# A two-layer graph network with routed experts on one core: the list of slots built on TensorE, and the second-layer bias added per block

**Profile.** How to read it: one execution, slowest core, us unless ns; L and a number is a source line. 1 busy time by engine, 2 the same in 40 slices (tenths; PEclk the granted TensorE clock), 3 DMA queues, 4 the chain that set the end, 5 groups by cost and what they waited for, 6 DMA issues and landing times. The chain is left out here.

```text
span 2438.2 us, 29083 instructions
## 1 busy us (share of the span) xinstructions
PE 2120.5 (87%) x8808; PEld 1251.0 (51%) x8809; DVE 1400.6 (57%) x3974; ACT 767.4 (31%) x1872; POOL 776.3 (32%) x862
## 2 busy tenths in 40 slices
PE   8988889989989889999879898699999875999992
PEld 4344444444444444444334453488888543777771
DVE  5883277886877878879754054378878531100002
ACT  2023122332332323323321220277777310222220
POOL 0000076666667666667710000011111003111113
PEclk9998999999999999999989898899999975999996
DMA  4012199999999999999960081634522132232434
GB/s 144 5 65 91 61 374 369 344 359 382 338 366 370 347 362 361 368 358 387 401 231 0 16 264 60 187 102 123 146 85 76 36 117 82 104 107 103 172 108 135
DMA packets 149312, 494.26 MB, mean 203 GB/s; under 512 B 21428, under 2 KB 22100, under 8 KB 149072
## 3 DMA queue, kind: packets, MB, share of 16 engines
q0 software_dynamic: 100720, 358.29, 39.7%
q1 hardware_dynamic: 48480, 134.63, 16.6%
HBM read 452.91 MB, written 39.94 MB: 202 GB/s over the span
## 5 line engine op out<-in xcount | busy, mean ns | idle before, releaser
L542 POOL DMA_INDIRECT m_ring<-in_table,m_rows_at x640 | 643.9, 1006 | 323.0 <-PE m_acc L787 156.5
L787 PE MATMUL m_acc<-m_ring,m_diag 128*128 128x512 f32 x1280 | 605.3, 626 | 88.0 <-ACT m_diag L709 86.6
L787 PEld LDWEIGHTS m_acc<-m_ring,m_diag 128*128 128x128 f32 x1280 | 248.9, 199 | 414.8 <-issue 272.7
L602 DVE CUSTOM_DVE_ANT_0 m_ring<-m_ring,m_coming,m_part 128x512 f32<-128x512 f32 x640 | 441.1, 750 | 31.9 <-DMA m_ring<-in_table,m_rows_at 21.8
L709 ACT ACTIVATE m_diag<-ident,m_inner 128x128 f32<-128x128 f32 x640 | 218.7, 394 | 102.8 <-DVE m_inner L602 102.1
L1816 PEld LDWEIGHTS e_psU<-e_rowsT,x_w 128*128 128x128 f32 x1472 | 170.6, 195 | 14.0 <-issue 14.0
L1816 PE MATMUL e_psU<-e_rowsT,x_w 128*128 128x128 f32 x1472 | 171.1, 278 | 2.7 <-DMA x_w<-in_we 1.6
L686 ACT ACTIVATE m_qz<-m_psQ,m_bq 128x128 f32<-128x128 f32 x80 | 29.2, 366 | 455.7 <-PE m_psQ L763 455.6
L1326 DVE TENSOR_TENSOR a_pT<-a_psT,a_pT 128x512 fp32r<-128x512 f32 (+1 forms) x240 | 140.1, 599 | 40.2 <-ACT a_pT L1361 38.0
L1825 PE MATMUL e_psY<-x_w,e_hT 128*128 128x512 f32 x368 | 161.7, 593 | 0.0
L1361 ACT ACTIVATE a_pT<-a_psT 128x512 fp32r<-128x512 f32 (+1 forms) x240 | 122.6, 528 | 97.0 <-PE a_psT L1260 97.0
(11 more groups left out here) (316 smaller groups left out, 2752.4 us busy)
## 6 DMA issues: line engine op xcount, KB each, us to landing
x_w<-in_we SPq DMA_DIRECT2D x16, 2048.0 KB, 11.2
xnT<-edge_log_counts SPq DMA_DIRECT2D x40, 640.0 KB, 4.0
m_ring<-in_table,m_rows_at POOLq DMA_INDIRECT x640, 6.2
qk_parts<-p_parts SPq DMA_DIRECT2D x32, 320.0 KB, 4.3
a_k<-qk_parts SPq DMA_DIRECT2D x32, 320.0 KB, 9.5
edge_shares<-shareT SPq DMA_DIRECT2D x10, 640.0 KB, 3.0
m_share<-edge_shares SPq DMA_DIRECT2D x10, 640.0 KB, 7.2
edge_log_counts<-p_log_cnt SPq DMA_DIRECT2D x10, 640.0 KB, 6.1
```

Of the source, the lines that this page charges most:

```text
L542: pool.indirect_dma_start(ring[:, slot, :], None, ins["table"], bass.IndirectOffsetOnAxis(rows_at[:, h, k:k + 1], 0)).then_inc(s_land[slot ...
L602: dve.tensor_tensor_reduce(ring[:, slot, 0:D], ring[:, slot, 0:D], coming[:, t % 2, :], part[:, b, k:k + 1], 0.0, ALU.mult, ALU.add, inner ...
L787: pe.matmul(acc[:, :], diag[:, h % 2 * TOPK + k, :], ring[:, nth % RING, D:2 * D], start=h + k == 0, stop=h * TOPK + k == HEADS * TOPK - 1 ...
```

**Timings so far.**

| | before |
|---|---|
| time, median of 3 runs | 2433.98 us (2432.14 to 2443.15) |
| span of the profiled execution | 2438.2 us |
| PE busy | 2120.5 us (87%) |
| DVE busy | 1400.6 us (57%) |
| POOL busy | 776.3 us (32%) |
| ACT busy | 767.4 us (31%) |
| first block of rows turned on TensorE | from 2054.36 us |
| blocks of the experts | 23, first PSUM copy at 2074.2 us, last at 2394.0 us |

**Reference program.**

```python
def _L1_ffn_ref(x, gw1, gb1, gw2, gb2, we1, be1, we2, be2):   # x: 1250 x 512, 8 experts, hidden 1024
    xf = x.reshape(-1, d)
    gate_logits = jax.nn.relu(xf @ gw1 + gb1) @ gw2 + gb2
    gate_weights = jax.nn.softmax(gate_logits, axis=-1)
    top_w, top_idx = jax.lax.top_k(gate_weights, TOP_K)       # TOP_K = 2
    top_w = jax.nn.softmax(top_w, axis=-1)
    combine = jnp.zeros((T, E), dtype=xf.dtype)
    combine = combine.at[jnp.arange(T)[:, None], top_idx].add(top_w)
    out = jnp.zeros_like(xf)
    for e in range(E):
        h = jax.nn.gelu(xf @ we1[e] + be1[e], approximate=False)
        y = h @ we2[e] + be2[e]
        out = out + combine[:, e:e + 1] * y
    return out.reshape(b, s, d)

def reference(...):
    xn = _layernorm(x)
    x = x + _L0_gnn_ref(xn, ...) + _L0_mix_ref(xn, ...)       # graph mean, linear attention
    x = x + _L0_ffn_ref(_layernorm(x), ...)                   # product-key memory
    xn = _layernorm(x)
    x = x + _L1_gnn_ref(xn, ...) + _L1_mix_ref(xn, ...)       # edge attention, token mix
    x = x + _L1_ffn_ref(_layernorm(x), ...)                   # the experts: what the diff touches
    return x
```

**Change tried.** The list is no longer built in memory. VectorE splits each slot number into block and lane, and compares them with running numbers: one mask over the 27 blocks, multiplied by the row number (less NP - 1), and one over the 128 lanes. Twenty matmuls of lane mask by block mask, summed in one PSUM tile, give `slots` after NP - 1 is added back, so that empty slots hold NP - 1. The bias no longer goes to the residual rows through a transposed combine matrix; `be2` is loaded into all 128 partitions (2 MB in SBUF), and each block's copy out of PSUM becomes an add of its expert's row. For that VectorE loops over the experts and their blocks. SyncE issues the loads ahead without waiting for GpSimd's constants.

```diff
-        row_id, spare = sb("row_id", [P, NT], U32), sb("spare", [P, BLOCKS], U32)
-        combT = sb("combT", [EXP, NT, P])
-        psG, psL, psC, psB = ps("psG", [P, 2, D]), ps("psL", [P, 3, NT, EXP]), ps("psC", [EXP, 3, D]), ps("psB", [P, 2, D])
...
         @block.sync
         def _(sp):
-            sp.wait_ge(s["iota"], 7)
-            sp.dma_start(c.slot_list.rearrange("(p b) a -> p (b a)", p=P), spare[:, :]).then_inc(s["list0"], 16)
-            sp.wait_ge(s["blank"], 1)
             for dst, src in ahead:
                 sp.dma_start(dst, src).then_inc(s["ahead"], 16)
+            sp.wait_ge(s["blank"], 1)
             for i in range(FEWEST, BLOCKS):
                 sp.dma_start(c.slot_rows[i * P:(i + 1) * P, :], blank[:, :]).then_inc(s["blanked"], 16)
             sp.wait_ge(s["blanked"], 16 * (BLOCKS - FEWEST))
-            sp.wait_ge(s["listed"], 16 * CHOICES * NT)
-            sp.dma_start(slots[:, 0:BLOCKS], c.slot_list.rearrange("(b p) a -> p (b a)", p=P), allow_slow_non_contiguous=True).then_inc(s["slots"], 16)
-            sp.wait_ge(s["slots"], 16)
             sp.wait_ge(s["ahead"], 16 * len(ahead))
         @block.gpsimd
         def _(pool):
             pool.iota(expert_i[:, :], pattern=[[1, EXP]], base=0, channel_multiplier=0).then_inc(s["iota"], 1)
-            pool.iota(row_id[:, :], pattern=[[P, NT]], base=0, channel_multiplier=1).then_inc(s["iota"], 1)
-            pool.iota(spare[:, :], pattern=[[0, BLOCKS]], base=NP - 1, channel_multiplier=0).then_inc(s["iota"], 1)
+            pool.iota(row_i[:, :], pattern=[[P, NT]], base=1 - NP, channel_multiplier=1).then_inc(s["iota"], 1)
+            pool.iota(lane_i[:, :], pattern=[[1, P]], base=0, channel_multiplier=0).then_inc(s["iota"], 1)
+            pool.iota(slots[:, BLOCKS:BLOCKS + 1], pattern=[[0, 1]], base=NP - 1, channel_multiplier=0).then_inc(s["iota"], 1)
             pool.memset(below[:, :], 1.0).then_inc(s["iota"], 1)
             pool.memset(ones[:, :], 1.0).then_inc(s["iota"], 1)
             pool.memset(blank[:, :], 0.0).then_inc(s["blank"], 1)
-            pool.wait_ge(s["iota"], 5)
-            pool.tensor_copy(expert[:, :], expert_i[:, :]).then_inc(s["iota"], 1)
-            pool.tensor_copy(slots[:, BLOCKS:BLOCKS + 1], spare[:, 0:1]).then_inc(s["iota"], 1)
+            pool.wait_ge(s["iota"], 6)
+            pool.tensor_copy(expert[:, :], expert_i[:, :]).then_inc(s["number"], 1)
+            pool.tensor_copy(row_id[:, :], row_i[:, :]).then_inc(s["number"], 1)
+            pool.tensor_copy(lane[:, :], lane_i[:, :]).then_inc(s["number"], 1)
             pool.affine_select(out=below[:, :], in_=below[:, :], compare_op=ALU.is_gt, fill=0.0, base=0,
                                pattern=[[1, P]], channel_multiplier=-1).then_inc(s["tri"], 1)
@@ -1596,13 +1594,6 @@
             pool.affine_select(out=member[:, NT - 1, :], in_=member[:, NT - 1, :], compare_op=ALU.is_ge, fill=0.0,
                                base=TAIL - 1, pattern=[[0, EXP]], channel_multiplier=-1).then_inc(s["member"], 1)
-            pool.wait_ge(s["slot"], 1)
-            pool.wait_ge(s["list0"], 16)
-            for i in range(CHOICES):
-                for t in range(NT):
-                    r = rows_of(t)
-                    pool.indirect_dma_start(c.slot_list, bass.IndirectOffsetOnAxis(slot_of[0:r, i, t:t + 1], 0),
-                                            row_id[0:r, t:t + 1], None).then_inc(s["listed"], 16)
         @block.tensor
         def _(pe):
@@ -1625,15 +1616,15 @@
             pe.matmul(psL[:, 1, :, :], below[:, :], member[:, :, :], start=True, stop=True)
             pe.matmul(psL[:, 2, :, :], ones[:, :], member[:, :, :], start=True, stop=True).then_inc(s["ranked"], 1)
-            pe.wait_ge(s["comb"], 1)
-            for t in range(NT):
-                mm = pe.transpose(psC[:, t // 4, t % 4 * P:(t % 4 + 1) * P], comb[:, t, :], c.ident[:, :])
-            mm.then_inc(s["turned"], 1)
-            pe.wait_ge(s["combT"], 1)
-            for t in range(NT):
-                if t >= 2:
-                    pe.wait_ge(s["x"], t - 1)
-                pe.matmul(psB[:, t % 2, :], combT[:, t, :], be2[:, :], start=True, stop=True).then_inc(s["bias"], 1)
+            pe.wait_ge(s["hot_block"], 1)
+            for i in range(CHOICES):
+                pe.wait_ge(s["hot_lane"], i + 1)
+                for t in range(NT):
+                    r = rows_of(t)
+                    mm = pe.matmul(psK[:, :], hot_lane[0:r, i, t, :], hot_block[0:r, i, t, :],
+                                   start=i + t == 0, stop=i == CHOICES - 1 and t == NT - 1)
+            mm.then_inc(s["listed"], 1)
...
-            act.wait_ge(s["turned"], 1)
-            act.activation(combT[:, :, :], psC[:, :, :].rearrange("p a (b n) -> p (a b) n", n=P)[:, 0:NT, :],
-                           ACT.Copy).then_inc(s["combT"], 1)
...
-            dve.wait_ge(s["iota"], 7)
+            dve.wait_ge(s["number"], 3)
             ids = expert[:, :].unsqueeze(1).to_broadcast([P, NT, EXP])
             for i in range(CHOICES):
                 dve.tensor_tensor(hit[:, i, :, :], wide(at[:, :, i]), ids, ALU.is_equal)
             dve.drain()
             dve.tensor_tensor(member[:, :, :], hit[:, 0, :, :], hit[:, 1, :, :], ALU.add).then_inc(s["both"], 1)
-            for i in range(CHOICES):
-                dve.tensor_tensor(part[:, i, :, :], hit[:, i, :, :], wide(share[:, i, :]), ALU.mult)
-            dve.drain()
-            dve.tensor_tensor(comb[:, :, :], part[:, 0, :, :], part[:, 1, :, :], ALU.add).then_inc(s["comb"], 1)
...
-            dve.tensor_copy(slot_of[:, :, :], slot_f[:, :, :]).then_inc(s["slot"], 1)
-            for t in range(NT):
-                dve.wait_ge(s["bias"], t + 1)
-                dve.tensor_tensor(c.x[:, t, :], c.x[:, t, :], psB[:, t % 2, :], ALU.add).then_inc(s["x"], 1)
+            dve.tensor_copy(slot_of[:, :, :], slot_f[:, :, :])
+            dve.drain()
+            dve.tensor_scalar(block_u[:, :, :], slot_of[:, :, :], 7, None, ALU.logical_shift_right)
+            dve.tensor_scalar(lane_u[:, :, :], slot_of[:, :, :], P - 1, None, ALU.bitwise_and)
+            dve.drain()
+            for i in range(CHOICES):
+                dve.tensor_tensor(hot_block[:, i, :, :], block_u[:, i, :].unsqueeze(2).to_broadcast([P, NT, BLOCKS]),
+                                  lane[:, 0:BLOCKS].unsqueeze(1).to_broadcast([P, NT, BLOCKS]), ALU.is_equal)
+            dve.drain()
+            for i in range(CHOICES):
+                hot = dve.tensor_tensor(hot_block[:, i, :, :], hot_block[:, i, :, :],
+                                        row_id[:, :].unsqueeze(2).to_broadcast([P, NT, BLOCKS]), ALU.mult)
+            hot.then_inc(s["hot_block"], 1)
+            for i in range(CHOICES):
+                dve.tensor_tensor(hot_lane[:, i, :, :], lane_u[:, i, :].unsqueeze(2).to_broadcast([P, NT, P]),
+                                  lane[:, :].unsqueeze(1).to_broadcast([P, NT, P]), ALU.is_equal).then_inc(s["hot_lane"], 1)
+            dve.wait_ge(s["listed"], 1)
+            dve.tensor_scalar(slots[:, 0:BLOCKS], psK[:, :], float(NP - 1), None, ALU.add)
...
-            total = total_of(dve)
             def keep_turned(n):
                 dve.wait_ge(s["turned"], n + 1)
                 dve.tensor_copy(rowsT[:, :, :], psT[:, :].rearrange("p (k n) -> p k n", k=KC)).then_inc(s["rowsT"], 1)
-            def keep_output(n):
+            def keep_output(n, e):
                 dve.wait_ge(s["down"], n + 1)
                 dve.wait_ge(s["stored"], n * 16)
-                dve.tensor_copy(y[:, :], psY[:, :]).then_inc(s["y"], 1)
+                dve.tensor_tensor(y[:, :].unsqueeze(1), psY[:, :].unsqueeze(1), be2[:, bass.ds(e, 1), :], ALU.add).then_inc(s["y"], 1)
             keep_turned(0)
-            with dve.Fori(0, total) as n:
-                dve.wait_ge(s["hidden"], n + 1)
-                keep_turned(n + 1)
-                keep_output(n)
+            with dve.Fori(0, EXP) as e:
+                first, many = first_of(dve, e), count_of(dve, e)
+                with dve.Fori(0, many) as j:
+                    n = first + j
+                    dve.wait_ge(s["hidden"], n + 1)
+                    keep_turned(n + 1)
+                    keep_output(n, e)
...
-        layers = sb("w1", [P, 2, KC, HID], F32), sb("w2", [P, 2, HC, D], F32), sb("be1", [P, EXP * HC], F32)
+        layers = (sb("w1", [P, 2, KC, HID], F32), sb("w2", [P, 2, HC, D], F32), sb("be1", [P, EXP * HC], F32),
+                  sb("be2", [P, EXP, D], F32))
         stage_gate(c, route, gate, [(layers[0][:, 0, :, :], chunked(ins["we1"][0])), (layers[1][:, 0, :, :], chunked(ins["we2"][0])),
-                                    (layers[2][:, :], ins["be1T"])])
+                                    (layers[2][:, :], ins["be1T"]),
+                                    (layers[3][:, :, :].rearrange("p e d -> p (e d)"),
+                                     ins["be2"].rearrange("e d -> (e d)").partition_broadcast(P))])
```

(27 more changed lines are left out.)

**Estimate beforehand.** It took a chain of latencies, not busy engines, as the bound: 35.4 us from slot numbers to first use becomes 12 to 16 us. Saving 19 to 23 us, say 21.5, from 2433.98 us gave 2412 us, between 2404 and 2419.

**Outcome.** The kernel now needs 0.98% less time.

| | before | after |
|---|---|---|
| time, median of 4 runs each | 2437.22 us (2432.14 to 2443.15) | 2412.77 us (2409.49 to 2416.98) |
| span of the profiled execution | 2438.2 us | 2415.3 us |
| ratio after/before | | 0.9902, 95% interval 0.9877 to 0.9927 |

The kernel is 1.0% faster; by the interval the gain is 18 to 30 us. (The 2433.98 us of the table of before are the median of the first three of these four runs.) The profile gives the gain a place. This is the timeline of the kernel after, from the slot numbers to the first block (start, us, engine, line); it answers to the earlier trace rows and, with the weight loads, to the first of the earlier trace rows.

The account below looks back on a forecast made before the run.

Parts of the forecast that it names:

- new path: From the slot numbers to the expert stage's first use of the list: 12 to 16 us instead of 35.4 us.
- first lane mask: On VectorE, the mask over lanes that the matmuls need first: ready some 3.9 us after the slot numbers.
- 6 to 10 us of matmuls: On TensorE, the list's 20 float matmuls as 40 passes, at up to 0.25 us each by the weight load.
- last add: After the list's matmuls, the add that completes the slots: 0.4 us.
- change of stage: From the finished list to its first use in the expert stage: 1.8 us, as with the old read-back.
- the time of a VectorE operation by its elements: VectorE's mask operations, estimated from a 512-element add and a 20-element cast: 0.45 us for 270 elements, 1.5 us for 1280.
- two passes for each float matmul: On TensorE, the list's 20 float matmuls run as 40 passes, at up to 0.25 us each.
- off the path: Second-layer bias adds on VectorE, running beside the scatters, do not delay the expert stage; removing them gains nothing.
- free in the expert stage: In the expert blocks, the copy out of PSUM becomes an add of the same size, 0.69 us either way.
- slower case of the forecast: VectorE's two register reads at each of eight experts delay TensorE about 4 us each: 2444 us; chance of slower 0.03.

**Why the prediction was right, and where its reasoning was not.**

**The main cause.** The kernel gained 24 us of 2437 (ratio 0.9902, 0.9877 to 0.9927). Nothing can start in the expert stage before the list of slots is complete, and in the traces the wait between the slot numbers and the first index copy fell from 35.4 to 14.2 us. About 25 us of the old wait was GpSimd issuing 20 scatters one after another, one every 1.26 us: leaving 10 of them out (with the bias added per block in both kernels) made the wait 13.0 us shorter in the trace and the kernel 13.7 us faster. And the new list could only show because the steps that add the bias to the residual rows, which ran beside the scatters, went as well.

**The size of the new path was forecast well.** The forecast was 12 to 16 us, made of 3.9 us to the first lane mask, 6 to 10 us of matmuls, 0.4 us for the last add and 1.8 us for the change of stage; measured were 3.6, 8.7, 0.2 and 1.6 us, 14.2 in all. Two prices carried it: the time of a VectorE operation by its elements (270 elements took 0.40 us and 1280 took 1.44 us; the estimates were 0.45 and 1.5), and two passes for each float matmul (20 matmuls, 40 passes, one every 0.22 us at a granted clock of 0.50, the 1.2 GHz level). The Trainium skill's page "TensorE: Matmul & The Clock Gate", section "LDWEIGHTS (loading the stationary operand)", gives a weight load in ns as its columns over 1.2, from which an estimate is 107 ns for 128 columns and 4.3 us for 40 loads. The trace does not agree for these float32 weights at that clock: 40 loads took 8.61 us, one every 215 ns, and the measurement decides.

**The total was met in part by luck.** 2412 us was forecast and 2412.77 measured. But the forecast took 21.5 us from the 2433.98 us then known for the kernel before, whose median is now 2437.22: the saving measured is 24.4 us, where the traces give this path 21.2. The four runs of the kernel before lie up to 11 us apart, those of the kernel after 7.5 us, so an agreement within 1 us says little.

**What failed: the bias steps were called off the path, and their removal worth nothing.** This holds only while the scatters last. With the bias added per block and the list still built by scatters, the kernel took 2433.75 us against 2436.11 (ratio 0.998 to 1.0011), no difference. With the list by masks and matmuls and the bias steps kept, it took 2430.92 us, 0.998 (0.9965 to 0.9996): about 5 us of the 24. The ten bias steps, each a matmul and a VectorE add through two PSUM buffers at 1.7 us, had been running beside the scatters; with the scatters gone they were what the barrier waited for. The last add ended 17.9 us after the slots were written, and the wait from the slot numbers to the first index copy was 32.1 us, almost the old 35.4. Putting the bias steps ahead of the list's matmuls did not help: 30.1 us, and 0.9977 (0.9962 to 0.9991) of the time. So the two gains do not add up: about 0 and 5 us apart, 24 us together. The total came out because the forecast priced a kernel with both parts; as an account of which part earns the gain it was wrong. The step it lacked: after taking a chain away, look up which hidden work ends next. The rows for it stood in the profile before; this is its last bias add:

```profile
2026.08 0.69 DVE L1730 TENSOR_TENSOR x_rows<-x_rows,r_psB 128x512 f32<-128x512 f32 x1 [1.02 <-PE r_psB L1636]
```

It ended at 2026.8 us, 15 us after the slot numbers and 10 us before the last scatter had been issued.

**Bias per block.** That it would be free in the expert stage was right: 391.4 us from the first index copy to the end before, 391.2 us after, 391.8 us with the bias per block and the old list. The slower case of the forecast, about 4 us for two register reads at each of eight experts reaching TensorE, did not happen: in the trace the two reads take about 1.3 us, and VectorE has about 6.5 us of idle time to hide them in. TensorE's idle time ahead of the two layers' matmuls was 2.4 us in the whole stage, against 2.7 us before. What the forecast did not have is a cost ahead of the path: in the three profiled kernels that add the bias per block the gate stage starts 3.4 to 4.0 us after TensorE's last work, in the three that do not 1.7 to 1.9 us. The times cannot show so little.

**What stays open.** Ahead of the slot numbers the profiled execution after is 1.4 us shorter than the one before. It begins the gate 1.8 us later, which goes with the bias per block as just said; what causes it is open. And its gate matmuls took 24.7 us at a mean granted clock of 0.91, against 27.8 us at 0.81 before. The four other kernels profiled, two of them with the old bias steps and two with the old list, all took 24.6 to 24.7 us at 0.91 or 0.92; the 3.1 us therefore look like a matter of that one execution and not of the change. Why its clock was lower is not known.

**What to carry to other kernels.**

A run of small indirect DMAs costs its issue on the engine, one after another; for the 2500 indices here, masks and matmuls wrote the same list in 12.5 us after the slot numbers instead of 34 us. Before shortening a chain, list what runs beside it until the same barrier: the gain ends at the next of these, and a change that is worth nothing alone may be the larger half of the gain together with another. Test such pairs one part at a time, both ways.

**What the runs showed of the hardware.**

- GpSimd issued an indirect DMA of up to 128 four-byte rows every 1.26 us: 0.96 us busy and 0.30 us between. Landing took 3.8 us (median), overlapped. The Trainium skill's page "DMA: Bandwidth & Descriptors", section "Anatomy of one DMA — SWDGE (gpsimd) path", says that the fixed cost of one DMA is mostly completion latency and not setup. For the last scatter the trace agrees: 0.96 us busy on GpSimd, then 3.7 us until the list could be read back. For the row of 20, the 13.0 us saved by leaving out 10 show that issue is what counts.
- Two register reads from SBUF on VectorE's sequencer took about 1.3 us together (0.30 us for the load itself of each); VectorE's idle time of about 6.5 us hid them.
- TensorE stayed at a granted clock of 0.50 (1.2 GHz) through all 40 passes of the list, 8.7 us of work with hardly a gap, having come from 11.4 us of idle time. In the kernel with the new list and the old bias steps queued behind it, it also stayed there through the 17.4 us of bias matmuls that followed.

Window of the kernel after: its length, busy us and count of PE, PEld, DVE, ACT and POOL, then the granted clock, DMA share and GB/s.

```profile
2011.90:2022.40 10.50, 8.71 (x40) 8.61 (x40) 3.01 (x4) 0.00 (x0) 0.00 (x0) 0.50 0.01 2
```

The same for the kernel with the bias steps behind the list, list and bias in turn:

```profile
2007.40:2017.90 10.50, 8.83 (x41) 8.80 (x42) 3.01 (x4) 0.00 (x0) 0.00 (x0) 0.50 0.00 0
2017.90:2036.00 18.10, 17.24 (x20) 5.89 (x20) 6.98 (x11) 0.00 (x0) 0.00 (x0) 0.50 0.00 0
```

Both stretches had been priced from rows at this level (a weight load at 0.25 us, a bias step at 1.7 us), and the sums held. Why the clock did not rise was not tested.
